# Two-layer graph kernel: scaling and bias of W1's partial sums on VectorE, h's statistics on ScalarE, u's aggregation one product later

### What is the reference?

```
# layer 0
agg = adj @ x / max(sum(adj), EPS)
x   = layernorm(x + relu(concat(x, agg) @ W0.T))
# layer 1: H = (adj != 0), w = adj's first row
def conv(x, W, b):
    m = Be * (H.T @ (x @ W.T))            # Be = 1 / (nodes of the hyperedge)
    return Dn * (H @ m) + b               # Dn = 1 / (H @ w)
h = relu(conv(x, W1, b1))                 # 128 x 1024
h = (h - mean(h)) * rsqrt(var(h) + 1e-5) * gamma + beta
x = layernorm(conv(h, W2, b2) + x)
```

### What does the change do?

1. The four partial sums e1, u4 (twice) and u3 are no longer scaled on ScalarE and biased in a second operation on GpSimd; one VectorE operation does both.
2. h's mean and variance are no longer taken by two bn_stats and a bn_aggr on VectorE. The ReLU on ScalarE accumulates the sum, VectorE makes the negated mean, and a Square on ScalarE with that mean as its bias accumulates the squares (its elements go into z_hi, which is overwritten later).
3. The high part of u's aggregation for the first graph of a pair moves from the end of an iteration to the next one, behind xw_high_passes.
4. In the first iterations: TensorE runs 14 matmuls of ones at the start and 16 ahead of the first W0 product; make_v and its copy move from iteration 2 to the end of iteration 0; W1's splitting moves from iteration 0 to iteration 2; the bound of W2 moves to iteration 0; W0's low parts come after the first scale_incidence; T4N is held in beta_rows.

```diff
-            def bias_e1(i):                      # gpsimd; bias_u4A, bias_u4B, bias_u3 likewise
-                pool.wait_ge(e1_scaled, i + 2)
...
-                nc.gpsimd.tensor_tensor(h[:, 0, 0:D], h[:, 0, 0:D], b1_all[:, 0:D], ALU.add).then_inc(e1_biased, 2)
-            def scale_e1(i, p):                  # scalar; scale_u4A, scale_u4B, scale_u3 likewise
...
-                nc.scalar.activation(h[:, 0, 0:D], hx_ps[:, :], ACT.Identity, scale=dn[:, p, 0:1]).then_inc(e1_scaled, 2)
+            def bias_e1(i, p):                   # vector; bias_u4A, bias_u4B (from u4), bias_u3 (from u2) likewise
+                dve.wait_ge(e1_done, i + 2)
+                dve.wait_ge(dn_done, i + 1)
+                h_free(i, 0)
+                nc.vector.scalar_tensor_tensor(out=h[:, 0, 0:D], in0=e1, scalar=dn[:, p, 0:1], in1=b1_all[:, 0:D],
+                                               op0=ALU.mult, op1=ALU.add).then_inc(e1_biased, 2)
...
-                nc.scalar.activation(h[:, s, :], h[:, s, :], ACT.Relu).then_inc(h_relued, 1)
+                if later(n, 1):
+                    act.wait_ge(mvh_done, n)
+                nc.scalar.activation(h[:, s, :], h[:, s, :], ACT.Relu, accum_out=sum_h[:, 0:1]).then_inc(h_relued, 1)
+            def squares_h(n, s):
+                act.wait_ge(mvh_done, n + 1)
+                if later(n, 1):
+                    act.wait_ge(z_lo_done, n)
+                    act.wait_ge(z_transposed[1 - s], transposes(n - 1, 1 - s))
+                nc.scalar.activation(z_hi[:, :], h[:, s, :], ACT.Square, bias=mvh[:, 0:1],
+                                     accum_out=sum_h[:, 1:2]).then_inc(sth_done, 1)
...
-            def stats_h(n, s, a):
-                dve.wait_ge(h_relued, n + 1)
-                nc.vector.bn_stats(sth[:, a, :], h[:, s, a * BANK:(a + 1) * BANK]).then_inc(sth_done, 1)
-            def aggregate_h():
-                nc.vector.bn_aggr(mvh[:, :], sth[:, :, :].rearrange("p a b -> p (a b)")).then_inc(mvh_done, 1)
+            def negate_mean_h(n):
+                dve.wait_ge(h_relued, n + 1)
+                if later(n, 1):
+                    dve.wait_ge(nbh_done, n)
+                nc.vector.tensor_scalar_mul(mvh[:, 0:1], sum_h[:, 0:1], -1.0 / DH).then_inc(mvh_done, 1)
...
+            def warm_up(count):                  # tensor
+                for _ in range(count):
+                    nc.tensor.matmul(hx_ps[:, 0:P], ones[:, :], ones[:, :], start=True, stop=True)
+            pe.wait_ge(consts, 5)
+            warm_up(14)
...
                 if within(i, GRAPHS):
                     xw_high_passes(i)
                 if within(i - 6, GRAPHS):
+                    aggregate_u_high(i - 6, 2 * ((e + 1) % 4))
                     aggregate_u_low(i - 6, 2 * ((e + 1) % 4))
...
-                if is_first(i - 2):
-                    make_v()
...
                     make_G(i + 2, 0)
+                if is_first(i + 2):
+                    warm_up(16)
+                if is_first(i):
+                    make_v()
+                    spread_max(0)
...
                     product_7(i - 2)
-                if within(i - 4, GRAPHS):
-                    aggregate_u_high(i - 4, 2 * ((e + 2) % 4))
```

More of the change, by code:

```diff
@@ L159, in two_layer_graph_kernel @@
         st1 = sb("st1", [P, 6])
-        sth = sb("sth", [P, HALVES, 6])
+        sum_h = sb("sum_h", [P, 2])
         mv0 = sb("mv0", [P, 2])
@@ L225, in two_layer_graph_kernel @@
             sem("p7_ready"))
-        e1_done, e1_scaled, e1_biased, e5_done, u2_done, u3_done, u4_done = (
-            sem("e1_done"), sem("e1_scaled"), sem("e1_biased"), sem("e5_done"), sem("u2_done"), sem("u3_done"),
+        e1_done, e1_biased, e5_done, u2_done, u3_done, u4_done = (
+            sem("e1_done"), sem("e1_biased"), sem("e5_done"), sem("u2_done"), sem("u3_done"),
             sem("u4_done"))
-        u4A_scaled, u4A_biased, u4B_scaled, u4B_biased, u3_scaled, u3_biased = (
-            sem("u4A_scaled"), sem("u4A_biased"), sem("u4B_scaled"), sem("u4B_biased"), sem("u3_scaled"),
-            sem("u3_biased"))
+        u4A_biased, u4B_biased, u3_biased = (
+            sem("u4A_biased"), sem("u4B_biased"), sem("u3_biased"))
         hAa_done, hAb_done, hBa_done, hBb_done = (
@@ L253, in two_layer_graph_kernel @@
                     T3: T_diff[:, :, :], T2: S[:, :, :].rearrange("p s n -> p (s n)").rearrange(
-                        "p (k n) -> p k n", n=D), T4N: T_diff[:, :, :]}
+                        "p (k n) -> p k n", n=D), T4N: beta_rows[:, :, :].rearrange("p k n -> p (k n)").rearrange("p (k n) -> p k n", n=D)}
         W1_ORDER = [B11, B21, B22, T3, T1, T2, T4N]
@@ L360, in _ @@
             pool.dma_start(scales[:, :, :], gamma_beta.rearrange("p (a k) -> p a k", a=2)).then_inc(scales_loaded, 16)
+            pool.wait_ge(scales_loaded, 16)
+            for k in range(KH):
+                nc.gpsimd.tensor_scalar_mul(beta_rows[:, k, :], ones[:, :], scales[:, 1, k:k + 1]).then_inc(
+                    beta_spread, 1)
             for j in range(PIECES):
@@ L374, in _ @@
             pool.wait_ge(T_made, 3)
-            pool.wait_ge(w_lo_done, W1_AT + 4)
+            pool.wait_ge(v_ready, 1)
             nc.gpsimd.tensor_tensor(w1_block[T4N], w1_block[B21], w1_block[T2], ALU.subtract).then_inc(T_made, 1)
[L377 to L380, removed]
             def sum_1(i):
@@ L456, in iteration @@
                     bias_base(i - 1, 2 * ((e + 1) % 2) + 1)
-                    bias_u4A(i - 2)
                     base(i - 1, 1, 2 * ((e + 1) % 2) + 1)
@@ L631, in product_6 @@
                 pe.wait_ge(e1_done, i + 2)
-                pe.wait_ge(e1_scaled, i + 2)
                 pe.wait_ge(S_hi_done, i + 2)
@@ L713, in iteration @@
                     xw_low_passes(i)
+                if is_first(i - 2):
+                    spread_max(1)
                 if within(i - 4, GRAPHS):
@@ L752, in iteration @@
                     l0_low_passes(i + 1)
-                if is_first(i):
-                    spread_max(0)
                 if within(i - 6, GRAPHS):
@@ L795, in relu @@
                     act.wait_ge(hBb_done, n + 1)
-                nc.scalar.activation(h[:, s, :], h[:, s, :], ACT.Relu).then_inc(h_relued, 1)
-            def root_h(n):
+                if later(n, 1):
+                    act.wait_ge(mvh_done, n)
+                nc.scalar.activation(h[:, s, :], h[:, s, :], ACT.Relu, accum_out=sum_h[:, 0:1]).then_inc(h_relued, 1)
+            def squares_h(n, s):
                 act.wait_ge(mvh_done, n + 1)
[L800 to L806, removed]
                 if later(n, 1):
@@ L809, in z_high, with root_h @@
                     act.wait_ge(z_transposed[1 - s], transposes(n - 1, 1 - s))
+                nc.scalar.activation(z_hi[:, :], h[:, s, :], ACT.Square, bias=mvh[:, 0:1],
+                                     accum_out=sum_h[:, 1:2]).then_inc(sth_done, 1)
+            def root_h(n):
+                act.wait_ge(sth_done, n + 1)
+                if later(n, 1):
+                    act.wait_ge(nbh_done, n)
+                nc.scalar.activation(sdh[:, 0:1], sum_h[:, 1:2], ACT.Sqrt, bias=eps_scaled[:, :],
+                                     scale=PART_SCALE ** -2 / DH).then_inc(sdh_done, 1)
+            def z_high(n, s):
+                act.wait_ge(nbh_done, n + 1)
+                act.wait_ge(sth_done, n + 1)
                 nc.scalar.activation(z_hi[:, :], h[:, s, :], ACT.Identity, bias=nbh[:, :], scale=sdh[:, 1:2]).then_inc(
@@ L903, in copy_e1 @@
                     act.wait_ge(u2_done, i)
+                    act.wait_ge(e1_biased, i)
                 nc.scalar.activation(e1, hx_ps[:, :], ACT.Identity).then_inc(e1_done, 2)
-            def scale_e1(i, p):
-                act.wait_ge(p1_ready, i + 2)
-                act.wait_ge(dn_done, i + 1)
-                h_free(i, 0)
-                nc.scalar.activation(h[:, 0, 0:D], hx_ps[:, :], ACT.Identity, scale=dn[:, p, 0:1]).then_inc(e1_scaled, 2)
             def copy_e5(i):
@@ L914, in copy_e5 @@
                 if later(i, 2):
-                    act.wait_ge(u4A_scaled, i)
-                    act.wait_ge(u4B_scaled, i)
+                    act.wait_ge(u4A_biased, i)
+                    act.wait_ge(u4B_biased, i)
                 nc.scalar.activation(u4, hz_ps[:, :], ACT.Identity).then_inc(e5_done, 2)
[L919 to L935, removed]
             def root1(n):
@@ L993, in iteration @@
                     x1_high(i - 1, 1)
+                if is_first(i - 2):
+                    w1_weights_high(0, 4)
                 if within(i - 4, GRAPHS):
-                    scale_u3(i - 4, 2 * ((e + 2) % 4) + 1)
+                    squares_h(i - 4, 0)
                 if within(i, GRAPHS):
                     adjT_high(i)
-                if is_first(i):
-                    w1_bound(0)
-                    w1_bound(1)
                 if within(i - 4, GRAPHS):
@@ L1005, in iteration @@
                     xT_high(i + 1, 2 * (e % 2) + 1)
```

(116 more changed lines are left out.)

21 lines of the change are left out of this document (removed).

### What does the profiler show before the change?

The page is one execution under the profiler, slowest core; times in us unless marked ns, Lnnn a source line. Parts: engine busy times, 40 slices in busy tenths (PEclk is TensorE's granted clock), DMA queues, the critical chain, the costliest instruction groups (busy, mean ns, idle before and its releaser), DMA issues.

```text
span 2377.3 us, 43678 instructions
## 1 busy us (share of the span) xinstructions
PE 2316.5 (97%) x11540; PEld 1351.0 (57%) x11540; DVE 2092.8 (88%) x5035; ACT 1371.2 (58%) x2349; POOL 1349.5 (57%) x985
## 2 busy tenths in 40 slices
PE   5799999999999999999999999999999999999996
PEld 3455555555555555555655655655655555555552
DVE  5889989888998989989889898888998989899885
ACT  4455555655555555555555555556556556555554
POOL 3555556555556556556556556556565565565563
PEclk9999999999999999999999999999999999999998
DMA  5133333333223223223323323323322332332312
GB/s 190 41 81 84 76 84 85 76 79 89 75 75 93 75 71 97 75 71 95 78 71 89 84 71 89 84 71 82 87 75 77 81 86 75 86 83 76 82 44 62
DMA packets 328776, 192.96 MB, mean 81 GB/s; under 512 B 276720, under 2 KB 293120, under 8 KB 328640
## 3 DMA queue, kind: packets, MB, share of 16 engines
q1 hardware_dynamic: 328384, 190.90, 31.6%
q0 software_dynamic: 256, 0.79, 0.1%
HBM read 90.97 MB, written 33.55 MB: 52 GB/s over the span
## 4 chain that ended last, share of the span: by engine, by line
PE 94%; DVE 0%; issue 0%; ACT 0%; DMA 0%; SPq 0%; DVEq 0%; ACTq 0%
PE uy_ps L681 9%; PE uy_ps L682 9%; PE uy_ps L687 9%; PE xw_ps L474 5%; PE l_ps L474 5%; PE xw_ps L480 5%; PE l_ps L480 5%; PE xw_ps L475 5%; PE l_ps L475 5%; PE hx_ps L502 3%; PE hx_ps L503 3%; PE hx_ps L506 3%; PE hy_ps L502 2%; PE hz_ps L506 2%; PE hz_ps L503 2%; PE hy_ps L506 2%
## 5 line engine op out<-in xcount | busy, mean ns | idle before, releaser
L681 PE MATMUL uy_ps<-w_hi,zT 128*128 128x512 f16 x1024 | 391.0, 382 | 4.3 <-DMA zT<-z_lo 3.5
L682 PE MATMUL uy_ps<-w_lo,zT 128*128 128x512 f16 x1024 | 389.6, 380 | 0.0
L389 POOL TENSOR_TENSOR S<-gxB 128x256 f32<-128x256 f32 x64 | 63.1, 987 | 406.8 <-issue 406.8
L687 PE MATMUL uy_ps<-w_hi,zT 128*128 128x512 f16 x1024 | 242.6, 380 | 0.0
L474 PE MATMUL xw_ps<-w_hi,xT_hi 128*128 128x512 f32 x512 | 221.1, 432 | 0.1
L474 PE MATMUL l_ps<-w_hi,xT_hi 128*128 128x512 f32 x512 | 214.9, 420 | 0.0
L433 POOL TENSOR_SCALAR stage_a<-v_all,dn 128x512 f32<-128x512 f32 x128 | 210.8, 1647 | 0.0
L432 POOL TENSOR_TENSOR stage_a<-x,b_all 128x512 f32<-128x512 f32 x128 | 176.8, 1381 | 59.4 <-DVE stage_a L1364 45.5
L419 POOL TENSOR_TENSOR h<-h,b_all 128x512 f32<-128x512 f32 x64 | 82.5, 1290 | 220.6 <-ACT h L935 220.6
L475 PE MATMUL xw_ps<-w_lo,xT_hi 128*128 128x512 f32 x512 | 204.6, 400 | 0.0
L810 ACT ACTIVATE z_hi<-h,nbh,sdh 128x1024 f16<-128x1024 f32 x128 | 158.4, 1237 | 77.5 <-DVE nbh L1340 75.1
(11 more groups left out here) (197 smaller groups left out, 6643.5 us busy)
## 6 DMA issues: line engine op xcount, KB each, us to landing
x_in<-in_x_pair SPq DMA_DIRECT2D x128, 512.0 KB, 3.6
out<-stage_a SPq DMA_DIRECT2D x128, 256.0 KB, 2.3
adj_in<-in_adj_pair SPq DMA_DIRECT2D x128, 128.0 KB, 2.2
stage_a<-in_W0T SPq DMA_DIRECT2D x4, 512.0 KB, 6.5
stage_a<-in_W2T SPq DMA_DIRECT2D x4, 512.0 KB, 9.3
zT<-z_hi SPq DMA_TRANSPOSE x128, 3.3
zT<-z_lo SPq DMA_TRANSPOSE x128, 3.2
h<-in_W1T SPq DMA_DIRECT2D x2, 512.0 KB, 8.9
```

What stands on the lines that cost most here:

```text
L681: nc.tensor.matmul(uy_ps[:, :], zT[:, s, 0, k, :], w2_hi[:, k, :], start=(k == 0), stop=False)
L682: nc.tensor.matmul(uy_ps[:, :], zT[:, s, 0, k, :], w2_lo[:, k, :], start=False, stop=False)
L687: done = nc.tensor.matmul(uy_ps[:, :], zT[:, s, 1, k, :], w2_hi[:, k, :], start=False, stop=(k == KH - 1))
```

### How long did it take before?

| what | before |
|---|---|
| median of 3 runs | 2378.67 us (2376.2 to 2379.35) |
| the profiled execution, its time | 2379.06 us |
| the profiled execution, its span | 2377.3 us |
| TensorE busy | 2316.5 us, 97% |
| VectorE busy | 2092.8 us, 88% |
| ScalarE busy | 1371.2 us, 58% |
| GpSimd busy | 1349.5 us, 57% |
| chain that ended last | TensorE 94% of the span |

### What was expected?

The prediction took TensorE, busy 997.98 of 1000 us, to bound the steady state, with gains mainly at the ends. Its terms, -2 (steady) -5 -3 -2 +2 = -10 us, gave 2368 us, range 2354 to 2383.

### What happened to the run time?

About level: a run takes 0.44% less time than it did.

The changed kernel takes 2366.53 us (median of 5 runs, 2366.02 to 2369.17); the kernel before, run beside it, 2377.06 us (2375.87 to 2379.35). The ratio is 0.9956, 95% interval 0.9942 to 0.9971: faster by 10.5 us. The profiled execution took 2366.49 us with a span of 2364.7 us, 12.6 us under that of before.

The account below looks back on a forecast made before the run.

Parts of the forecast that it names:

- The steady state can give back only about 4 us (2 us in the sum): Steady state: TensorE busy 997.98 of 1000 us, so only about 4 us in all can come back; counted as -2 us.
- VectorE gets about 1.3 us fuller per pair: VectorE, per pair of graphs: loses 2.7 us of statistics, gains at most 4.1 us of scale-and-bias; about +1.3 us net.
- The fuller VectorE may release TensorE late, 0.4 us a pair: Strongest way to slower: PSUM bank released 0.4 us late in 64 pairs, 26 us; about 2395 us. Slower by over 0.2%: 0.22.
- 5 us for the v product: Start: putting the v product ahead of TensorE's second wait (5.14 us) can hide about 5 us.
- 3 us for the warm-up: Start: warm-up matmuls ahead of the first weights should save some 3 us of half-speed work, clock 0.83 from 40 to 60 us.
- 2 us for W1's splitting: First iterations: moving W1's splitting into the next iteration can cost a few us again; counted as +2 us.
- The end gives 2 us: End, TensorE busy 22.32 of 37 us: h without the GpSimd bias may come 2 us sooner.

### Why the total came out as predicted, and the steps did not

The main cause of the measured gain is the move of u's aggregation behind the next W0 product: made alone in the kernel before, it brought 2370.36 us against 2379.74 us, ratio 0.9956, the same ratio as the whole change (2366.53 against 2377.06 us), so the rest of the change nets to about nothing. The profiles put the gain in three parts: the start up to TensorE's first product with W2, the middle up to the 122nd of these 128 products, and the end. The middle gained 8.8 us, the start 6.9 us, and the end lost 3.2 us, about half of what the start had gained. The forecast of 2368 us was 1.5 us off, but the terms behind it were not these; that they summed to the right total was luck.

- **The steady state can give back only about 4 us (2 us in the sum), the wait of u's aggregation included.** This step failed, and it is the largest miss. It read TensorE's busy time, 998 of 1000 us, as a limit. The middle of the run fell from 2170.3 to 2161.5 us, 8.8 us, with the busy time unchanged. TensorE had waited about 0.26 us for VectorE's u_lo, the low part of u, at the end of 46 of 61 iterations, 11.8 us in all; a matmul's row is 0.38 us long and the next one may start after 0.215 us, so most of such a wait is drawn as busy. With the aggregation one product later this wait is gone. A second delay, in one iteration of four, stayed and only moved (4.8 us in all before, 6.4 us after, where TensorE waits for VectorE's scaled adjacency). The Trainium skill says this of the busy row in "Trainium Kernel Development and Optimization", section Performance Expectations: matmul busy time is a bad metric for how close a kernel is to roofline, because matmuls are pipelined. The traces agree: at 998 of 1000 us busy in both kernels, the same 10886 matmuls of the middle took 8.8 us less.
- **VectorE gets about 1.3 us fuller per pair, which holds.** VectorE did hold the work; the sum was wrong in size and sign. The fused operations take 3.2 us a pair, not 4.1, and VectorE's busy time in 1000 us fell from 897.9 to 882.5 us. An operation that the change doesn't touch gained most: the low part of x1 took up to 1643 ns before, beside GpSimd's bias additions, and at most 689 ns after, with those gone; in 1000 us it fell from 56.8 to 38.3 us. The small operations on node degrees (dcol, 128 x 2) fell from 31.3 to 14.2 us. The Trainium skill, "SBUF — State Buffer", section SBUF: two separate sides, has VectorE and GpSimd share one pair of ports: where a VectorE operation has two SBUF inputs and a GpSimd one reads SBUF, the one that starts first holds the pair for its whole instruction. The trace agrees for the low part of x1: from 1000 to 2000 us the 28 instances beside a bias addition took 1095 to 1495 ns, the 28 others 676 to 689 ns. No run here took the ports apart from other causes.
- **The fuller VectorE may release TensorE late, 0.4 us a pair.** This danger was real, at about three times the size, and the new order of the aggregation covers it: VectorE now does one scale-and-bias (0.95 us) ahead of u_lo, and with the aggregation put back in its old place TensorE waited 66.4 us for u_lo in 62 waits, 1.07 us on average, and the kernel took 2436.04 us. So VectorE's part needs the new order; the order, as its run alone shows, doesn't need VectorE's part.
- **The start gives 5 us for the v product and 3 us for the warm-up, less 2 us for W1's splitting: 6 us.** The start gave 6.9 us in the profiled executions (119.3 to 112.4 us). Against the changed kernel with the old first iterations it gave 5.0 us up to the first product with W2, 5.9 us of span, and 8.1 us between the medians (2374.61 and 2366.53 us). The sum about holds and the parts don't. Without the warm-up matmuls the kernel took 2366.56 us, ratio 0.9942, so that term is nil, although the first product then does run at half speed. Its 3 us were read from 40 to 60 us, where matmuls of ones that end before 9.78 us did not help: the granted clock there was 0.83 before and 0.66 after. The step left out the part that seems to count most: W0's low parts now stand behind the first scaling of the incidence matrix, so that TensorE's first W0 product starts at 9.78 instead of 14.44 us. With that order alone put back (and the matmuls of ones still in line) the kernel took 2374.81 us. There 8.0 of 10.2 us of delay were passed on; by that ratio, as an estimate, the 4.7 us are worth some 3.7 us of the 6.9, or less, as the shorter delay without the warm-up was almost all taken up. The rest lies with the v product and W1's splitting, which were not told apart. What was moved into the second iteration costs more than 2 us: TensorE reached the second W0 pair 8.5 us earlier (34.23 against 42.70 us) with the 7.0 us of the v product already behind it, a lead of 15.5 us, and kept 6.9 us. One of its waits there, 2.30 us, is for an operation (xw_lo) that stands behind four low parts of W1 on VectorE.
- **The end gives 2 us because h no longer goes through GpSimd.** This step failed: the end got 3.2 us longer, from 87.7 to 90.9 us. The change put a new wait there, which the step overlooked though the diff shows it: the Square writes its elements into z_hi, so it waits for the transposes of the graph before, and TensorE idled 5.3 us ahead of the last but one u product. With a tile of its own for the squares the end took 85.1 us and the kernel 2360.76 us, ratio 0.9925. That end is 2.6 us shorter than before, so a gain of about the forecast size is there without the wait; which part of the change gives it was not told apart. Some of the loss is clock, 1.7 us between the last two u products: the granted clock of the last 37 us was 0.80 against 0.88 before, and the first eight matmuls of the last u product ran at the 1.2 GHz level, 0.43 us from start to start; before, that product ran in steps of 0.22 us.

So the total was hit by luck: a gain in the middle four times as large as its term (8.8 against 2 us) met a loss at the end that wasn't foreseen (3.2 us instead of a gain of 2).

### What carries over to other kernels?

When an engine reads as 99.8% busy with pipelined work, compare the distances from start to start, and the count of instructions in equal windows: waits shorter than the tail of an instruction are drawn as busy, and moving one product in front of a waiting one can recover them. When work moves to an in-order engine, check what now stands ahead of the operation that another engine waits for. And an elementwise result that nobody reads still needs a place to be written: put it where no one waits for a buffer, since a spare 2 KB per partition was worth about 6 us here (2360.76 against 2366.53 us).

### What was not expected of the hardware?

- A matmul of 128 x 512 in f16 shows as 0.38 us, starts 0.215 us after the one ahead at full clock, and hides up to 0.17 us of waiting.
- Half-speed matmuls in the first W0 product cost next to nothing here: twelve starts at 0.43 us instead of 0.23 us put the second product that makes G back by 1.15 us (18.65 against 17.50 us), and 0.1 us of that was left at 112 us. That is not so everywhere: in the run with the aggregation moved alone, matmuls at a granted clock of 0.66 from 52.0 to 55.8 us were part of a delay of 2.6 us that was still there at 121.86 us.
- VectorE's low part of x1 (two on-chip inputs of 512 columns) ranged from 676 to 1643 ns in the kernel before. From 1000 to 2000 us all 28 that ran while GpSimd added biases were long, and none of the 28 others. A 128 x 2 operation, too, took 1236 ns beside a bias addition and 163 ns without.
